# A recurrence kernel: transposes of keys and of normed outputs in halves at the ends of four slots, and w loaded by itself

## The diff under test

In slot 0 and slot 1 four transposes of keys each stand behind the pieces of W_o, in slot 2 and slot 3 four transposes of normed outputs each. The numbers of bank use follow, and so do the waits that guard the banks. ScalarE's copies and scalings are split in the same way. The load of w no longer waits for the transposes of keys, and has its own semaphore.

```diff
-        LEVEL_USE, SUMS, KEYS, TURNED = (0, 4, 5, 6, 9, 10, 11), 1, 2, 7
+        LEVEL_USE, SUMS, KEYS, TURNED = (0, 3, 5, 7, 9, 10, 11), 1, (2, 4), (6, 8)
...
                 if has(i, -1):
-                    sp.wait_ge(kt_done.sem, kt_done.now(i - 1))
+                    sp.wait_ge(k_done.sem, k_done.now(i - 1))
                     sp.wait_ge(r_done.sem, r_done.now(i - 1))
                     sp.wait_ge(p_done.sem, p_done.now(i - 1))
-                    load_kw(i, parity, 1)
+                    load_w(i, parity, 1)
+                    sp.wait_ge(kt_done.sem, kt_done.now(i - 1))
+                    load_k(i, parity, 1)
...
@@ ScalarE's body
                     copy_sums(i)
-                if has(i, 1):
-                    copy_keys(i)
                 if has(i, 3):
                     y_high(i, parity)
+                if has(i, 1):
+                    copy_keys(i, 0)
                 if has(i):
                     place_r(i, parity, 2)
                     copy_turned(i)
+                if has(i, 1):
+                    copy_keys(i, 1)
+                if has(i):
                     place_r(i, parity, 3)
+                if has(i, 2):
+                    scale_norm(i, 0)
+                if has(i):
                     place_r(i, parity, 4)
                 if has(i, 1):
                     squares(i)
+                if has(i, 2):
+                    scale_norm(i, 1)
                 if has(i):
                     place_r(i, parity, 5)
-                if has(i, 2):
-                    scale_norm(i, 0)
-                    scale_norm(i, 1)
-                if has(i):
                     place_r(i, parity, 6)
...
@@ wait_bank of TensorE
                 if l == 0:
                     pe.wait_ge(yt_done.sem, old(yt_done, i, 3))
+                elif l == 1:
+                    pe.wait_ge(wide_done.sem, wide_done.now(i - 1))
                 elif l == 2:
                     pe.wait_ge(d_copied.sem, d_copied.now(i))
-                elif l == 3:
-                    pe.wait_ge(kt_copied.sem, kt_copied.now(i - 1, 0))
-                elif l == 6 and has(i, 2):
+                elif l == 5 and has(i, 2):
                     pe.wait_ge(yt_done.sem, yt_done.now(i - 2, 0))
                 else:
-                    pe.wait_ge(cp_done.sem, cp_done.now(i, {1: 0, 4: 2, 5: 3, 6: 1}[l]))
+                    pe.wait_ge(cp_done.sem, cp_done.now(i, {3: 1, 4: 2, 5: 2, 6: 3}[l]))
...
@@ body of TensorE
                         bonus_sums(i)
-                    if l == 0 and has(i, 1):
-                        turn_keys(i, parity, 0)
-                        turn_keys(i, parity, 1)
                     if l == 1 and has(i):
                         turn_sums(i)
                     if l in (1, 2) and has(i, 1):
                         outputs(i, pair, parity, l - 1)
-                    if l == 3 and has(i, 2):
-                        turn_norm(i, 0)
-                        turn_norm(i, 1)
                     if l in SECOND and has(i, 4):
                         project(i - 4, parity, 1, SECOND[l])
+                    if l in (0, 1) and has(i, 1):
+                        turn_keys(i, parity, l)
+                    if l in (2, 3) and has(i, 2):
+                        turn_norm(i, l - 2)
```

More of the change, by code:

```diff
@@ L920, in recurrence_phase @@
         consts, zeroed = sem("consts"), sem("zeroed")
-        kw_loaded = [sem(f"kw_loaded{n}") for n in range(2)]
+        k_loaded = [sem(f"k_loaded{n}") for n in range(2)]
+        w_loaded = [sem(f"w_loaded{n}") for n in range(2)]
         r_loaded = [sem(f"r_loaded{n}") for n in range(2)]
@@ L1033, in _, with load_k, load_w @@
                                      u[j][:, GB * half:GB * half + GB]).then_inc(consts, 16)
-            def load_kw(i, parity, of):
+            def load_k(i, parity, of):
                 q = (parity + of) % 2
                 cols = bass.ds((i + of) * CHUNK, CHUNK)
-                for tile, src in ((wb, wT), (kb, kT)):
-                    sp.dma_start(tile[:, q], src[:, :, cols]).then_inc(kw_loaded[q], 16)
+                sp.dma_start(kb[:, q], kT[:, :, cols]).then_inc(k_loaded[q], 16)
+            def load_w(i, parity, of):
+                q = (parity + of) % 2
+                cols = bass.ds((i + of) * CHUNK, CHUNK)
+                sp.dma_start(wb[:, q], wT[:, :, cols]).then_inc(w_loaded[q], 16)
             def load_r(i, parity, of):
@@ L1049, in load_v @@
                 sp.dma_start(vb[:, q], v[cols, :]).then_inc(v_loaded[q], 16)
-            load_kw(0, 0, 0)
+            load_w(0, 0, 0)
+            load_k(0, 0, 0)
             load_r(0, 0, 0)
@@ L1116, in block_decays @@
                 q = (parity + of) % 2
-                dve.wait_ge(kw_loaded[q], 32 * (use_of(pair, parity, of) + 1))
+                dve.wait_ge(w_loaded[q], 16 * (use_of(pair, parity, of) + 1))
                 dve.wait_ge(k_done.sem, old(k_done, i, 2 - of))
@@ L1131, in products @@
                 q = (parity + of) % 2
-                dve.wait_ge(kw_loaded[q], 32 * (use_of(pair, parity, of) + 1))
+                dve.wait_ge(k_loaded[q], 16 * (use_of(pair, parity, of) + 1))
                 dve.wait_ge(r_loaded[q], 16 * (use_of(pair, parity, of) + 1))
@@ L1333, in scale_norm, with copy_keys @@
                 for b in range(GB * g, GB * g + GB):
-                    scaled = act.activation(yt[:, b, :], bank_of(TURNED + g)[:, (b % GB) * P:(b % GB + 1) * P],
+                    scaled = act.activation(yt[:, b, :], bank_of(TURNED[g])[:, (b % GB) * P:(b % GB + 1) * P],
                                             ACT.Identity, bias=bet[:, b:b + 1], scale=gam[:, b:b + 1])
                 scaled.then_inc(yt_done.sem, 1)
[L1338 to L1343, removed]
+            def copy_keys(i, g):
+                if g == 0:
+                    act.wait_ge(s_done.sem, old(s_done, i, 2))
+                act.wait_ge(kt_done.sem, kt_done.now(i - 1, g))
+                act.copy(kt[:, 512 * g:512 * g + 512], bank_of(KEYS[g])[:]).then_inc(kt_copied.sem, 1)
             def squares(i):
@@ L1425, in wait_bank @@
                     pe.wait_ge(yt_done.sem, old(yt_done, i, 3))
+                elif l == 1:
+                    pe.wait_ge(wide_done.sem, wide_done.now(i - 1))
                 elif l == 2:
                     pe.wait_ge(d_copied.sem, d_copied.now(i))
-                elif l == 3:
-                    pe.wait_ge(kt_copied.sem, kt_copied.now(i - 1, 0))
-                elif l == 6 and has(i, 2):
+                elif l == 5 and has(i, 2):
                     pe.wait_ge(yt_done.sem, yt_done.now(i - 2, 0))
                 else:
-                    pe.wait_ge(cp_done.sem, cp_done.now(i, {1: 0, 4: 2, 5: 3, 6: 1}[l]))
+                    pe.wait_ge(cp_done.sem, cp_done.now(i, {3: 1, 4: 2, 5: 2, 6: 3}[l]))
             def level(i, pair, parity, l):
                 if l == 0:
-                    pe.wait_ge(kw_loaded[parity], 32 * (pair + 1))
+                    pe.wait_ge(k_loaded[parity], 16 * (pair + 1))
                 else:
@@ L1496, in turn_norm @@
                 pe.wait_ge(n_done.sem, n_done.now(i - 2))
[L1497 to L1500, removed]
-                else:
+                if not isinstance(i, int) or i <= NCH:
+                    pe.wait_ge(kt_copied.sem, kt_copied.now(i - 1, g))
+                else:
+                    pe.wait_ge(kt_copied.sem, kt_copied.now(NCH - 1))
+                if not has(i):
                     pe.wait_ge(wide_done.sem, wide_done.now(NCH - 1))
@@ L1504, in turn_norm @@
                 for b in range(GB * g, GB * g + GB):
-                    mm = pe.transpose(bank_of(TURNED + g)[:, (b % GB) * P:(b % GB + 1) * P],
+                    mm = pe.transpose(bank_of(TURNED[g])[:, (b % GB) * P:(b % GB + 1) * P],
                                       nrm[:, b * P:(b + 1) * P], ident[:])
@@ L1509, in turn_keys @@
             def turn_keys(i, parity, g):
-                if g:
-                    pe.wait_ge(wide_done.sem, wide_done.now(i - 1))
-                else:
+                if g == 0:
                     pe.wait_ge(cp_done.sem, cp_done.now(i - 1, 5))
-                pe.wait_ge(k_done.sem, k_done.now(i - 1))
+                    pe.wait_ge(k_done.sem, k_done.now(i - 1))
+                elif has(i):
+                    pe.wait_ge(cp_done.sem, cp_done.now(i, 0))
                 for b in range(GB * g, GB * g + GB):
-                    mm = pe.transpose(bank_of(KEYS + g)[:, (b % GB) * P:(b % GB + 1) * P],
+                    mm = pe.transpose(bank_of(KEYS[g])[:, (b % GB) * P:(b % GB + 1) * P],
                                       kb[:, 1 - parity, b, :], ident[:])
```

## The computation

```python
def step(S, inputs):
    r_t, k_t, v_t, w_t = inputs
    kv = k_t[..., :, None] * v_t[..., None, :]
    out_t = jnp.einsum('bhn,bhnm->bhm', r_t, u[None, :, :, None] * kv + S)
    S = kv + w_t[..., :, None] * S
    return (S, out_t)
...
out = (out - mean) * jax.lax.rsqrt(var + EPS)      # by head
out = out.reshape(Bq, Tq, Cq) * ln_gamma + ln_beta
out = out * g
return jnp.einsum('bta,ca->btc', out, W_o)
```

## Baseline

| | |
|---|---|
| time, median of 3 runs | 3401.14 us (3400.11 to 3402.72) |
| profiled execution, its own time | 3399.11 us |
| its span | 3397.3 us |
| granted TensorE clock, mean | 0.955 |
| PE busy | 3135.3 us (92%) |
| PE weight load | 2382.2 us (70%) |
| DVE busy | 1887.1 us (56%) |
| ACT busy | 1238.6 us (36%) |
| POOL busy | 972.8 us (29%) |

### Profiler output for the unedited kernel

How to read it: one execution, slowest core, us unless ns; L and a number is a source line. 1 busy time by engine, 2 the same in 40 slices (tenths; PEclk the granted TensorE clock), 3 DMA queues, 4 the chain that set the end, 5 groups by cost and what they waited for, 6 DMA issues and landing times. The chain is left out here.

```text
span 3397.3 us, 61365 instructions
## 1 busy us (share of the span) xinstructions
PE 3135.3 (92%) x22368; PEld 2382.2 (70%) x22368; DVE 1887.1 (56%) x2578; ACT 1238.6 (36%) x2101; POOL 972.8 (29%) x685
## 2 busy tenths in 40 slices
PE   5999769999999999996999957999999999969999
PEld 2222158888888888884888846877777777758887
DVE  5766155456555654555544347777777777443332
ACT  3555322222222222221222136666666666322221
POOL 1110044434343343432334222323233233012211
PEclk9999579999999999997999967999999999979999
DMA  6544353336333543333333134444444444232221
GB/s 202 166 144 123 111 167 120 122 122 180 123 123 120 165 134 122 125 117 110 122 121 122 62 100 131 132 125 131 123 132 132 130 130 131 75 122 88 88 86 68
DMA packets 332814, 420.00 MB, mean 124 GB/s; under 512 B 32664, under 2 KB 198040, under 8 KB 332600
## 3 DMA queue, kind: packets, MB, share of 16 engines
q1 hardware_dynamic: 332600, 416.87, 39.1%
HBM read 270.51 MB, written 144.71 MB: 122 GB/s over the span
## 5 line engine op out<-in xcount | busy, mean ns | idle before, releaser
L694 POOL TENSOR_TENSOR p_xx<-p_h 128x512 f32<-128x512 f32 x256 | 392.1, 1533 | 1044.4 <-DVE p_prod L746 875.9
L855 PE MATMUL p_out<-p_hi,p_whi 128*128 128x512 f32 x1536 | 604.0, 393 | 5.3 <-DVE p_wlo L733 5.3
L855 PE MATMUL p_out<-p_lo,p_whi 128*128 128x512 f32 x1536 | 604.4, 393 | 0.0
L855 PE MATMUL p_out<-p_hi,p_wlo 128*128 128x512 f32 x1536 | 603.8, 393 | 0.0
L746 DVE SCALAR_TENSOR_TENSOR p_prod<-p_mix,p_maa,p_xx 128x512 f32<-128x512 f32 x256 | 192.1, 750 | 629.9 <-issue 463.4
L807 ACT ACTIVATE p_stage<-p_out 128x512 f32<-128x512 f32 x256 | 153.2, 598 | 776.0 <-PE p_out L855 775.9
L1286 ACT COPY r_rbd<-r_rb 64x512 f32<-64x512 f32 x448 | 282.7, 631 | 327.0 <-DVE r_rb L1147 303.2
L1098 POOL TENSOR_TENSOR r_kb<-r_kb,r_decays 128x512 f32<-128x512 f32 x192 | 226.7, 1181 | 562.5 <-PE r_a L1448 468.2
L738 DVE TENSOR_TENSOR p_lo<-p_xf,p_hi 128x512 fp32r<-128x512 f32 x256 | 365.0, 1434 | 0.2
L855 PEld LDWEIGHTS p_out<-p_hi,p_whi 128*128 128x128 f32 x1536 | 291.3, 190 | 69.3 <-issue 5.8
L855 PEld LDWEIGHTS p_out<-p_hi,p_wlo 128*128 128x128 f32 x1536 | 291.3, 190 | 64.6
(11 more groups left out here) (135 smaller groups left out, 5066.9 us busy)
## 6 DMA issues: line engine op xcount, KB each, us to landing
p_h<-hT SPq DMA_DIRECT2D x256, 256.5 KB, 2.9
p_factor<-in_factors SPq DMA_DIRECT2D x128, 256.0 KB, 2.9
n_x<-in_hidden SPq DMA_DIRECT2D x32, 512.0 KB, 6.4
hT<-n_h SPq DMA_DIRECT2D x64, 256.0 KB, 2.9
wT<-n_stage SPq DMA_DIRECT2D x64, 256.0 KB, 2.0
kT<-p_stage SPq DMA_DIRECT2D x64, 256.0 KB, 2.1
rT<-p_stage SPq DMA_DIRECT2D x64, 256.0 KB, 2.1
gT<-p_stage SPq DMA_DIRECT2D x64, 256.0 KB, 2.1
```

The lines of the kernel that those rows point to most:

```text
L694: pool.tensor_tensor(xx[:, b % 2, :], h[:, b, 0:WIN], h[:, b, 1:WIN + 1], ALU.subtract).then_inc(xx_ready.sem, 1)
L855: mm = pe.matmul(ps_out[n % 4][:], left, right, start=b == 0 and xs is hi and ws is w_hi, stop=b == CB - 1 and xs is lo)
```

## Timing with the edit

The kernel now needs 0.85% more time.

| | before | after |
|---|---|---|
| time, median | 3400.68 us (3400.11 to 3402.72, 4 runs) | 3428.03 us (3424.70 to 3437.86, 4 runs) |
| ratio after/before, 95% interval | | 1.0085 (1.0065 to 1.0104) |
| profiled execution, its own time / span | 3399.11 / 3397.3 us | 3437.86 / 3436.1 us |
| granted TensorE clock, mean | 0.955 | 0.948 |
| recurrence, first four chunks | 123.4 us | 127.8 us |

The kernel is slower by 27 us in the median. The profiled execution after is the slowest of its four, 38.8 us longer in span. The last two rows of the table come from the two timelines of TensorE, from the start of level 0 of one chunk to that of a later one; the chunks are numbered from 0. The stretch with the loop holds 32.4 of the 38.8 us, the first four chunks 4.4 us; the recurrence itself begins 1.5 us later, and the phase behind it is as long as before within half a microsecond.

The account below looks back on a forecast made before the run. The prediction took TensorE to bound the recurrence once W_o is in play. It summed 3401 + 5 (changes of kind) + 2 (first chunks) = 3408 us, then forecast 3406 us as the switch may be partly hidden, range 3393 to 3416.

Parts of the forecast that it names:

- TensorE sets the pace in the recurrence: Recurrence with W_o: 20.5 us of TensorE idle from 2200 to 2800 us, all charged to issue; relaxed waits already met.
- the halves of ScalarE's scaling: Before placing r for level 4: about 0.5 us margin remains, from slots of nearly 4 us; some may be lost.
- The early w load has nothing to shorten: Recurrence: the wait for w, like every wait the change relaxes, was already met in time, so loading early gains nothing.
- Each further change of kind of work on TensorE: Four slots a chunk: an extra switch at 0.1 us gives 0.4 us, 11 us over 28 chunks; half taken, +5 us.
- The first chunks: No W_o to hide behind: four transposes moved to slots 1 and 2 lengthen the chain 0.43 us each time, about +2 us.
- The strongest way to faster: Bonus sums: the 1.5 us issue wait falls away, 19 us over 13 pairs, 3382 us; over 0.2% faster had chance 0.18.

## Looking back

### Why the prediction was wrong

The main cause of the slower time is the early load of w (512 KB). It goes out right behind the load of g (512 KB), 2 us before level 0 of the chunk to which TensorE's loop jumps back, and the packet of instructions that TensorE is taken to need behind the jump then starts 1.4 us later (2.2 us after level 0 in place of 0.8); the wait, 1.5 us a turn before, becomes 3.1 us, and the clock drops behind it in nine turns of 11. With that load alone put back behind the transposes of keys the changed kernel took 3400.2 us, the time of before (3399.9 us beside it); with that load alone made early, in the kernel before, the time was 3432.1 us. That the load is the cause is shown by these two; how it delays the instructions is read from the record of packets.

- **TensorE sets the pace in the recurrence, none of its waits is for another engine, and the waits on banks that the change relaxes were met in time.** Right for the chunks with W_o. Where no jump comes in (the untouched chunks), 27.66 us a chunk became 27.69 us; the halves of ScalarE's scaling, for which some loss was allowed, cost nothing there that shows.
- **"The early w load has nothing to shorten".** True, but taken to mean that it has no effect. This is the step that failed. An early transfer cannot shorten a wait that does not exist, but it can lengthen another: the only waits in the list for 2200 to 2800 us, 20.5 us, were all marked issue and came once in two chunks, at the jump. The prediction read them as something that hangs on the code alone, and did not ask what comes through the DMA queues at that moment. In the chunks behind a jump, slots 0 and 1 together take 4.6 us more than in an untouched chunk, in place of 1.9; over 11 turns that is 30 of the 32.4 us that the loop's stretch grew in the profiled execution.
- **Each further change of kind of work on TensorE costs up to 0.1 us, in all +5 us.** Wrong in size: 0.03 us a chunk, about +1 us. From a W_o product to a transpose there is no cost (0.23 us from start to start, as from product to product), and the 0.1 us between W_o and the level merely moved behind the transposes.
- **The first chunks: +2 us.** The way was right, the size too small. The traces show +3.7, +4.3 and +4.4 us over four chunks in the three kernels whose TensorE has the new order. In slot 1 of each of three early chunks TensorE still runs at the low clock, and four transposes of keys take 1.04 to 1.05 us there, not the 0.43 us that the estimate took from a busy chunk: 3.1 us in place of 1.3.
- **The strongest way to faster: the issue wait of 1.5 us hangs on the code that follows it and falls away, 19 us over 13 pairs of chunks.** It did not. The order of the code moved the wait by a few products, from inside the bonus sums to just behind them, and left its length: with w's load put back it was 15.5 us in 600, against 14.8 us. The count was also high: the loop jumps back 11 times, so all of this wait was worth 16.5 us.
- **The range, 3393 to 3416 us.** It held only the effects of TensorE's order. With those effects alone the kernel took 3400.2 us, inside it; the measured 3428.0 us lies outside through the load.

How the 32.4 us split by which the loop's stretch grew in the profiled execution: the longer wait is 1.65 us a turn ((31.3 - 14.8) / 10), 18 us in 11 turns. The low clock can be read by comparing turns of the same trace. In nine of the 11 the granted clock fell to 0.50, the 1.2 GHz level, behind the wait; there slots 0 and 1 exceed an untouched chunk's by 4.9 us on average, with a wait of 3.1 us. In the other two it stayed at 1.00, and the excess was 3.2 us with a wait of 3.17 us, so nothing beyond the wait. The low clock thus cost about 1.8 us in each of nine turns, some 16 us. Against this stand 4 us, which leaves 30: before the change the wait stood inside the bonus sums and cost 0.4 us a turn beyond its length (1.9 against 1.5 us). This is a comparison inside one trace; no kernel was built that held the clock up.

The Trainium skill, "Runtime: NRT & Kernel Launch", section "Instruction fetch mechanics", says that a taken branch whose target is not among the pages held makes the engine wait for a DMA fetch of the target page. The traces agree in that, of the chunks 7 to 28, those behind a jump and no others have a packet of 16 KB in the first 3 us behind the start of level 0, and that 1.1 us of wait a turn stays even with no data in the queues. But the long wait does not stand right at the jump: level 0 and 13 or all 16 of the bonus products come first, after a wait of 0.5 to 0.8 us on average.

What the runs do not settle: whether the request for the instructions is made at the same moment in every kernel and then stands behind the data, or is itself made later. The packet starts 0.3 us after level 0 with empty queues and on average 2.2 to 2.5 us after it with two loads in them, near the end of the data, which speaks for the first. Two turns do not fit that simply: one packet started at 1.6 us with 172 KB of data still to come, and one at 0.9 us though the data had run out at 0.1 us. The record of packets does not name the engine that a packet is for; that it is TensorE's is taken from TensorE going on 2.2 to 2.9 us behind it every time.

### What to carry to other kernels

In this kernel the wait marked issue that came once a turn of a loop was the place where the engine got its next instructions, and its length depended on what the DMA queues held just then. Where a profile shows such a wait, look at what is issued in the 3 us ahead of the jump before moving a load "early for free". Holding back a load that has slack until TensorE was past the jump gained 5 us here; adding one there cost 28 to 32. Four transposes moved behind the W_o products of a busy chunk cost next to nothing (0.03 us a chunk in all), but in the first chunks, where TensorE has no such work, they lie bare on the chain, and at the low clock they took 1.05 us in place of 0.53.

### What the runs showed of the hardware that was not expected

- The long wait behind a loop's jump on TensorE was 1.1 us with no data in flight, 1.5 us with one load of 512 KB issued 2.7 us ahead of level 0, 2.4 us with one issued 2.1 us ahead, and 3.1 to 3.3 us with two (means of a turn). A second wait, ahead of level 0, was 0.5 to 0.8 us in all six kernels.
- The packet of instructions mostly started when the data were nearly drained: 2.2 us after level 0 where the data end at about 2.6 us, with 82 KB or less of the two loads still to come in all but one of the 22 turns with two loads. The Trainium skill, "DMA: Bandwidth & Descriptors", section "Queues, rings and completion order", has each DMA engine take turns between queue rows by whole packets. By that alone a request at hand at the jump would not have to wait until the data were nearly drained; the measured start decides, though no run shows the moment of the request.
- The length of a wait alone did not decide the clock behind it. No wait of 0.9 to 2.2 us in the three kernels of 3395 to 3400 us was followed by a lower granted clock. In the others it fell to 0.50 behind waits from 1.9 to 3.7 us, in 9, 9 and 4 of 11 turns, and stayed at 1.00 behind one of 3.6 us.
